# A four-sequence transformer tower: 28 row maxima beside the FFN instead of 20, and the value products of two attention steps issued together

## The edit

The products and reduces of 28 maxima of the next sequence now lie beside its predecessor's FFN (five per hidden chunk in the first four chunks, two in the last four), with two banks in turn throughout; the hidden sums use two banks from the fourth chunk on. The attention loop is left with 35 maxima, three a step at first; the first sequence, which has no FFN ahead of it, keeps its 21 and a list of its own, so its pass is taken out of the loop. In the attention loop the values of two steps are weighed together, behind the third transposed score of each even step; the last two steps are weighed singly. The turned maxima of a group come ahead of the turned outputs in bank 7, and some waits move with them. The diff, without the loop headers of SyncE, GpSimd and ScalarE, where the first sequence is taken out in the same way:

```diff
--- before.py
+++ after.py
@@ -28,12 +28,10 @@
 STK = MAXROW + 2
 SLOTS = 3
 MG = GH * NT
-FFN_MAX = MG + 4
-LEAD = FFN_MAX + 1
-ONE_BANK = 12
+FFN_MAX, FFN_FIRST = 28, 5
+LEAD, LEAD_0 = FFN_MAX + 1, MG + 5
 STEPS = NG * NT
 ATT_STEP = 10
-STACK = 6
 NARROW = 12
 WIDE = GH * NARROW
 LAST = STEPS - 2
...
@@ -173,14 +171,18 @@
         ODD, EVEN, LOW1, LOW2 = 5, 5, 0, 4
         SUM, UP, LOW_SUM = (0, 1, 6, 7), (2, 3, 4), (4, 7)
 
-        def max_bank(n, first=False):
-
-
-            if n < MG and first:
-                return 4 + n % 3
-            if n < FFN_MAX:
-                return 5 if n < ONE_BANK else 4 + n % 2
-            return 5 if n < LEAD else 3 + n % 3
+        def max_bank(n, lead):
+
+
+            if n >= lead:
+                return (4, 5, 3)[(n - lead) % 3]
+            if n == lead - 1:
+                return 5
+            return 5 - n % 2 if lead == LEAD else 4 + n % 3 if n < MG else 4 + n % 2
+
+        def up_bank(k):
+
+            return UP[k] if k < 3 else UP[(k - 3) % 2]
 
         def scoresT_bank(n):
 
...
@@ -507,7 +511,7 @@
                         if i == 0 and kb == 1 and g >= 1:
                             wait("pv_done", NT * g)
                             act.activation(attT[:, :], bank[6], ACT.Copy).then_inc(S["attT_made"], 1)
-                        if more and n in range(GH * ATT_STEP + 2, GH * ATT_STEP + 10, 2):
+                        if more and n in range(GH * ATT_STEP + 3, GH * ATT_STEP + 11, 2):
                             att_high(wait_next, (n - GH * ATT_STEP) // 2 - 1, ATT)
                         if i == 3 and s == ATT_STEP + 2:
                             turned_high(wait, 0, 0)
...
@@ -541,7 +545,7 @@
                     wait("hid_sum", k + 1)
                     if k >= GELUS:
                         wait("hid_l", k - GELUS + 1)
-                    act.activation(gelu[:, k % GELUS, :], bank[UP[k % 3]], ACT.Gelu, bias=b1_col[:, k:k + 1])\
+                    act.activation(gelu[:, k % GELUS, :], bank[up_bank(k)], ACT.Gelu, bias=b1_col[:, k:k + 1])\
                         .then_inc(S["gelu_made"], 1)
                     hidden_high(k)
                 if more:
...
@@ -678,12 +683,12 @@
                     bank[V[i // 2]][:, D * (i % 2):D * (i % 2 + 1)].rearrange("p (h d) -> p h d", d=HD),
                     v_bias[:, :].rearrange("p (h d) -> p h d", d=HD), ALU.add).then_inc(S["v_made"], 1)
 
-            def max_of(wait, n, first=False):
+            def max_of(wait, n, lead=LEAD):
 
                 g = n // MG
                 at = n % MG
                 wait("scores", n + 1)
-                dve.reduce_max(row_max[:, g % 2, at:at + 1], bank[max_bank(n, first)], axis=AX.X)\
+                dve.reduce_max(row_max[:, g % 2, at:at + 1], bank[max_bank(n, lead)], axis=AX.X)\
                     .then_inc(S["reduced"], 1)
 
             def max_low(wait, g):
...
@@ -728,16 +733,16 @@
             for i in range(NT):
                 values(first, i)
             for n in range(MG):
-                max_of(first, n, True)
+                max_of(first, n, LEAD_0)
             mix_low(seq_waits(dve, 0, 1), 0, MIX_FIRST)
             max_low(first, 0)
             mix_low(seq_waits(dve, 0, 1), 1, MIX_FIRST)
-            for n in range(MG, LEAD):
-                max_of(first, n)
+            for n in range(MG, LEAD_0):
+                max_of(first, n, LEAD_0)
             for n in (2, 3):
                 qk_low(first, n)
 
-            def sequence(b, more):
+            def sequence(b, more, lead=LEAD):
 
                 wait, wait_next = seq_waits(dve, b), seq_waits(dve, b, 1)
 
...
@@ -754,17 +759,20 @@
 
 
                 dve.wait_ge(ffn_l, 4)
-                for n in range(LEAD, NG * MG):
-                    max_of(wait, n)
-                    if n % MG == 2 and n > 2 * MG:
+                for n in range(lead, NG * MG):
+                    max_of(wait, n, lead)
+                    if n in (2 * MG + 5, 3 * MG):
                         max_low(wait, n // MG - 1)
-                    if n == 3 * MG - 1:
+                    if n == 3 * MG + 1:
                         normalise(0)
+                max_low(wait, NG - 1)
+                if more:
+                    att_mask(wait_next, 0, ATT)
                 normalise(1)
-                max_low(wait, NG - 1)
                 if more:
                     for k in range(NT):
-                        att_mask(wait_next, k, ATT)
+                        if k:
+                            att_mask(wait_next, k, ATT)
                         att_low(wait_next, k, ATT)
                 turned_low(wait, 0, 0)
                 if more:
...
@@ -860,7 +868,7 @@
 
                 hidden_low(0)
                 for k in range(NH - 1):
-                    beside = () if not more else range(3 * k, 3 * k + 3) if k < 4 else range(4 + 2 * k, 6 + 2 * k)
+                    beside = () if not more else range(FFN_FIRST * k, FFN_FIRST * (k + 1)) if k < 4 else range(12 + 2 * k, 14 + 2 * k)
                     for n in beside[:-1]:
                         max_of(wait_next, n)
                     hidden_low(k + 1)
...
@@ -898,7 +906,8 @@
                     for j in range(ND):
                         mix_low(seq_waits(dve, b, 2), j)
 
-            with dve.Fori(0, B - 1) as b:
+            sequence(0, True, LEAD_0)
+            with dve.Fori(1, B - 1) as b:
                 sequence(b, True)
             sequence(B - 1, False)
 
...
@@ -932,14 +941,18 @@
                                      onehotT[:, k, :], start=(k == 0), stop=(k == ND - 1))
                 last.then_inc(S["qg_sum"], 1)
 
+            def mix_part(wait, j, part, banks):
+                for k in range(NT):
+                    last = pe.matmul(bank[banks[j]][:, P * k:T], onehot[:, k, P * j:P * (j + 1)],
+                                     toep[part][:, 0:T - P * k], start=(part == 0 and k == 0),
+                                     stop=(part == 1 and k == NT - 1))
+                if part:
+                    last.then_inc(S["mix_sum"], 1)
+
             def mix_product(wait, j, banks=MIX):
                 wait("hot_made", NT)
                 for part in range(2):
-                    for k in range(NT):
-                        last = pe.matmul(bank[banks[j]][:, P * k:T], onehot[:, k, P * j:P * (j + 1)],
-                                         toep[part][:, 0:T - P * k], start=(part == 0 and k == 0),
-                                         stop=(part == 1 and k == NT - 1))
-                last.then_inc(S["mix_sum"], 1)
+                    mix_part(wait, j, part, banks)
 
             def ev_product(wait, i, banks=EV):
                 if i < ND:
...
@@ -1020,23 +1033,25 @@
                 for k in range(ND):
                     qk_half(n, k)
 
-            def scores_for_max(b, ahead, n, first=False):
+            def scores_for_max(b, ahead, n, lead=LEAD):
 
                 g, hd, i = n // MG, n // NT % GH, n % NT
-                buffers = 3 if first and n < MG or n >= LEAD else 1 if n < ONE_BANK or n == FFN_MAX else 2
+                buffers = 3 if n > lead + 1 or lead == LEAD_0 and n < MG else 1 if n == lead - 1 else 2
                 if n >= buffers:
 
                     seq_waits(pe, b, ahead)("reduced", n - buffers + 1)
                 if n % MG == 0:
                     pe.wait_ge(stack_in[g], b * 96 + (ahead * 96 + 96))
                 at = T * hd
-                pe.matmul(bank[max_bank(n, first)], q_stack[0:80, g % SLOTS, at + P * i:at + P * (i + 1)],
+                pe.matmul(bank[max_bank(n, lead)], q_stack[0:80, g % SLOTS, at + P * i:at + P * (i + 1)],
                           k_stack[0:80, g % SLOTS, at:at + T], start=True, stop=True).then_inc(S["scores"], 1)
 
             def turn_max(wait, g, after=0):
                 wait("reduced", after or MG * (g + 1))
-                if g >= 2:
-                    wait("att_out", g - 1)
+                if g == 2:
+                    wait("max_l", g)
+                if g == 3:
+                    wait("att_out", g - 2)
                 pe.transpose(bank[7 if g else 5][0:MG, 0:P], row_max[:, g % 2, :], ident[:, :])\
                     .then_inc(S["max_turned"], 1)
 
...
@@ -1069,30 +1084,33 @@
             first("v_made", NT)
             first("qk_l", 2)
             for n in range(MG):
-                scores_for_max(0, 0, n, True)
+                scores_for_max(0, 0, n, LEAD_0)
 
                 if n in (2, 4):
                     second("ev_made", n // 2)
                     ev_product(second, n // 2 + 1, EV_FIRST)
-                elif n in (7, 10):
-                    j = (n - 7) // 3
-                    second("ev_made", ND + j + 1)
-                    mix_product(second, j, MIX_FIRST)
+                elif n in (7, 8, 10, 11):
+                    j, part = divmod(n - 7, 3)
+                    if not part:
+                        second("hot_made", NT)
+                        second("ev_made", ND + j + 1)
```

(101 more changed lines are left out.)

## The program it belongs to

```python
h = token_layer(idx, v, Wk, Wq, Wv)                       # (4, 512, 256)
x = layernorm(h)
q, k, v = split_heads(x @ qkv_w.T + qkv_b)                # 16 heads of 16
scores = einsum('bhnd,bhmd->bhnm', q, k) / sqrt(16)
attn = softmax(scores, axis=-1)
h = h + einsum('bhnm,bmhd->bnhd', attn, v) @ out_w.T + out_b
y = layernorm(h)
g = gelu(y @ W1.T + scale * (y @ m1.T) + b1)              # m1, m2 from tokens 1 to 16 of y
h = h + g @ W2.T + scale * (g @ m2.T) + b2
```

## Baseline

| What | Value |
|---|---|
| median of the measured runs | 505.63 us |
| the profiled execution's own time | 501.12 us |
| its span in the trace | 499.4 us |
| PE (TensorE products) busy | 470.5 us, 94% |
| DVE (VectorE) busy | 333.4 us, 67% |
| ACT (ScalarE) busy | 276.2 us, 55% |
| L686, 256 row maxima on DVE | 164.3 us, 684 ns each |
| L503, 256 exponentials on ACT | 138.4 us, 604 ns each |
| L1033, 256 score products for the maxima on PE | 105.6 us |
| L1108, 256 transposed score products on PE | 101.8 us |
| L1119, value products on PE, 8 records a step | 69.0 us |
| granted TensorE clock, mean | 0.988 |

### Its profile

How to read it: one execution, slowest core, us unless ns; L and a number is a source line. 1 busy time by engine, 2 the same in 40 slices (tenths; PEclk the granted TensorE clock), 3 DMA queues, 4 the chain that set the end, 5 groups by cost and what they waited for, 6 DMA issues and landing times.

```text
span 499.4 us, 8201 instructions
## 1 busy us (share of the span) xinstructions
PE 470.5 (94%) x2664; PEld 329.5 (66%) x2664; DVE 333.4 (67%) x714; ACT 276.2 (55%) x493; POOL 63.0 (13%) x88
## 2 busy tenths in 40 slices
PE   4989699999999999999999999999999999997994
PEld 2977455575778855575778855575778855435784
DVE  3685878745877888745877888744877887714524
ACT  6664247675354377675354377675354377783440
POOL 4128000000300320000300320000300320001200
PEclk9999969999999999999999999999999999999999
DMA  7527114000350234000350234000350234000001
GB/s 222 190 41 87 43 22 66 3 2 22 71 57 1 42 66 64 1 1 21 71 55 0 41 66 64 1 1 21 71 55 0 41 67 65 3 1 2 0 1 42
DMA packets 14836, 21.12 MB, mean 42 GB/s; under 512 B 3168, under 2 KB 7136, under 8 KB 14816
## 3 DMA queue, kind: packets, MB, share of 16 engines
q1 hardware_dynamic: 14816, 20.87, 23.3%
HBM read 5.92 MB, written 2.10 MB: 16 GB/s over the span
## 4 chain that ended last, share of the span: by engine, by line
PE 77%; DVE 7%; DMA 5%; issue 3%; ACT 3%; SPq 3%; POOL 1%; DVEq 1%; POOLq 0%
PE bank L1108 11%; PE bank L1119 10%; PE bank L1033 10%; PE bank L1274 10%; PE bank L1285 10%; PE bank L913 7%; DMA q_stack<-qk_l 4%; PE bank L1014 4%; DVE row_max L686 3%; PE bank L939 2%; PE bank L949 2%; PE bank L997 2%; PE bank L931 2%; PE bank L1198 2%; SPq L270 1%
## 5 line engine op out<-in xcount | busy, mean ns | idle before, releaser
L686 DVE TENSOR_REDUCE row_max<-bank 128x1 f32<-128x512 f32 x256 | 164.3, 684 | 52.1 <-PE bank L1033 51.0
L503 ACT ACTIVATE probs<-bank 128x512 f32<-128x512 f32 x256 | 138.4, 604 | 72.5 <-PE bank L1108 71.9
L1033 PE MATMUL bank<-k_stack,q_stack 80*128 80x512 f32 x256 | 105.6, 420 | 3.8 <-DVE qk_l L670 1.7
L1108 PE MATMUL bank<-q_stack,k_stack 98*128 98x512 f32 x256 | 101.8, 433 | 0.3 <-ACT probs L503 0.2
L1108 PEld LDWEIGHTS bank<-q_stack,k_stack 98*128 98x128 f32 x256 | 46.5, 193 | 58.8 <-ACT probs L503 38.7
L1119 PE MATMUL bank<-probs,v_ext 128*32 128x512 f32 x512 | 69.0, 612 | 0.7 <-ACT probs L503 0.7
L1033 PEld LDWEIGHTS bank<-k_stack,q_stack 80*128 80x128 f32 x256 | 49.8, 195 | 23.8 <-DVE row_max L686 11.5
L1285 PE MATMUL bank<-w_h,hot 128*128 128x272 f32 x256 | 57.1, 289 | 0.0
L361 POOL TENSOR_TENSOR rstd<-var_eps,minus_half 128x2 f32<-128x2 f32 x16 | 11.7, 730 | 259.6 <-DVE var_eps L637 259.6
L1285 PEld LDWEIGHTS bank<-w_h,hot 128*128 128x128 f32 x256 | 43.6, 189 | 1.2 <-ACT hot L538 0.8
L1285 PE MATMUL bank<-w_l,hot 128*128 128x272 f32 x128 | 36.9, 288 | 0.0
(11 more groups left out here) (175 smaller groups left out, 758.5 us busy)
## 6 DMA issues: line engine op xcount, KB each, us to landing
k_stack<-qk_h SPq DMA_DIRECT2D x32, 128.0 KB, 3.9
q_stack<-qk_h SPq DMA_DIRECT2D x32, 128.0 KB, 4.9
k_stack<-qk_l SPq DMA_DIRECT2D x16, 128.0 KB, 4.4
q_stack<-qk_l SPq DMA_DIRECT2D x16, 128.0 KB, 5.3
out_dram<-h SPq DMA_DIRECT2D x16, 128.0 KB, 3.8
probs<-in_idx_dram SPq DMA_DIRECT2D x5, 256.0 KB, 3.3
probs<-in_wqkvT_dram SPq DMA_DIRECT2D x1, 768.0 KB, 6.4
probs<-in_w2T_dram SPq DMA_DIRECT2D x1, 768.0 KB, 9.4
```

Source lines behind the costliest of these rows:

```text
L503: act.activation(probs_ring[:, s % PROBS, i, :], bank[scoresT_bank(n)], ACT.Exp, scale=float(HD) ** -0.5).then_inc(S["exped"], 1)
L686: dve.reduce_max(row_max[:, g % 2, at:at + 1], bank[max_bank(n, first)], axis=AX.X)\
L1033: pe.matmul(bank[max_bank(n, first)], q_stack[0:80, g % SLOTS, at + P * i:at + P * (i + 1)], k_stack[0:80, g % SLOTS, at:at + T], start=Tr ...
L1108: pe.matmul(bank[scoresT_bank(n)], k_stack[0:STK, g % SLOTS, T * i + P * kb:T * i + P * (kb + 1)], q_stack[0:STK, g % SLOTS, T * i:T * (i ...
```

## On the chip

Slower: a run takes 3.4% more time than it did.

The changed kernel took 525.19 us in the median of five runs (519.47 to 532.14) against 505.63 us (503.2 to 510.14) for the kernel before; the ratio is 1.0335, with a 95% interval of 1.0266 to 1.0404. It is slower by some 17 us.

The account below looks back on a forecast made before the run. TensorE was taken to bound the kernel both in attention and in the FFN. From 505.6 us, 4.5 us off for paired value products, 3 off for VectorE's pacing and 1.2 on for FFN waits gave 499.3 us, range 495 to 504.5.

Parts of the forecast that it names:

- saving 4.5 us: Attention loop: pairing value products saves 0.12 to 0.25 us for each of 28 pairs, 3.4 to 7 us; 4.5 us taken.
- ScalarE's pace: Attention steps with three maxima: ScalarE's five exponentials between pairs take about 3.3 us, as TensorE's 14 products do; hence 4.5 us.
- at even cost: Eight products of 0.235 us move out of attention and into the FFN, three times, with no net cost.
- the end of VectorE's pacing: Attention steps 0 and 1: the 1.2 us loss to VectorE's reduces mostly goes, 1.0 us off in each of three sequences.
- crowded FFN chunks: First four FFN chunks get tight with two banks, adding 0.4 us of waits per sequence, 1.2 us in all.
- The FFN's term: FFN: eight more reduces bring VectorE to 23.5 us against TensorE's 25.9 us; it fits, with 0.4 us of waits per sequence.
- Attention's term: Attention steps 0 and 1: besides eight products leaving, 1.0 us of waits goes in each of three sequences, 3 us.
- The way to the other side: TensorE waits 0.5 us per pair for exponentials, crowded FFN chunks 1 us each for VectorE; about 509 us; slower, chance 0.12.

## Review

### Why the prediction was wrong

The prediction was 499.3 us, faster; the kernel took 525.19 us, slower by 3.4%. Its main cause is that the value products of two steps are issued as one block, which leaves VectorE idle beside each block and late after it: put into the kernel before, the block and the order that goes with it cost 15 us instead of saving 4.5 us. Three causes were measured. One on top of the other they are some 5 us for the first sequence taken out of the loop, 6 us for the 28 maxima with the new order, and 7 us for the blocks, together 18 us, against 17 and 19 us measured. They are not independent: the block costs 15 us with its order alone and 7 us behind everything else, and that difference was not taken apart.

**The largest cause is the block of 16 value products.** Put into the kernel before, together with the new order of turned maxima and turned outputs, it made 518.05 us of 502.89 us, 15 us. Taken by itself out of the changed kernel, with that order left in place, it brought 519.97 and 523.07 us, the changed kernel's executions at a high mean clock beside it, down to 513.9 us, 7 us. So 7 us are the block's own; how the 15 us divide between block and order is open. The prediction counted what the block does for TensorE, at least 0.12 us a pair and perhaps 0.25 us, and here it was even short: a block takes 1.85 us, with its entry and exit about 2.03 us, and two steps singly take 2 x 1.18 = 2.36 us, so it saves 0.33 us a pair. The step that failed is the one after it, that TensorE's saving is the kernel's saving, with only ScalarE's pace taken off. VectorE was never counted beside the block. Its two or three banks of scores are soon reduced, after which it idles 1.3 to 1.65 us, where single value products of 1.00 us left 0.58 us; and at 0.61 us a reduce it cannot make that up, so TensorE is held to 0.60 us for two products that need 0.47 us. Three pairs of steps went from 19.35 to 22.10 us. With half of each reduce left out, the loss of block and order fell from 15 to 7 us (503.64 us with them, 496.67 us without): VectorE's reduces are about half of it. In that run one pair of steps took 6.03 us with 17 products, against 6.11 us with 16 where the value products go singly, so the saving shows; the pairs that still lost had a wait of 1.06 us for the stack of group 3 and of 0.44 us behind VectorE's wait for the turned outputs. ScalarE's share was not measured by itself.

The Trainium skill ("TensorEngine Tiling (Array Packing)", Key Properties) says that changing the tiling mode drains TensorE. The traces agree as far as they go: each entry and exit of the 32-column products costs about 0.1 us over the ordinary pace.

**The second cause was not in the prediction at all: the first sequence is taken out of the loop.** In the kernel before with only this edit, VectorE stood still for 5.1 us at the one taken branch of its loop, and the kernel took 508.98 us against 504.7 us (ratio 1.0107, interval 1.0051 to 1.0163). In the changed kernel the same stop was 4.4 us. In the trace of before, VectorE's first reduce after the branch comes 1.09 us after the last instruction ahead of it, and the wait is for TensorE. By the Trainium skill ("Runtime: NRT & Kernel Launch", Instruction fetch mechanics) a taken branch whose target is outside the window of loaded pages has to fetch it before it goes on. The trace agrees in so far as VectorE has nothing to wait for in the 4.4 us and one packet of an instruction queue moves inside the stop, at 307.2 us; with only this edit on the kernel before it is the same, at 293.0 us. The kernel before, which branches back at the same place, has no such packet from 170 to 390 us and no stop. That this packet is what VectorE waited for is likely and not shown, and why the loop of before escapes it was not tried.

**The third is the 28 maxima.** With the value products singly but all else as changed, the kernel took 513.9 us, 11 us over before; 4 to 5 us of that are the stop at the branch. The prediction moved eight products from attention to the FFN at even cost, with 1 us off a sequence for the end of VectorE's pacing and 0.4 us on for crowded FFN chunks. The FFN's term was mis-sized: the FFN grew by 2.8 us a sequence, 1.9 us of work and 0.9 us besides, and the whole stretch outside attention by 3.1 us, from 55.9 to 59.0 us. Attention's term failed: 1.9 us of work left it and 1 us of waits was to go, yet in that run the second sequence's attention took 55.93 us instead of 56.51 us, first transposed score to first output product, and the fourth's 50.49 us instead of 50.56 us. Steps 0 and 1 took 4.34 us for 14 products that need 3.29 us, so of their 1.2 us of loss 1.05 us stayed, no longer by VectorE's pace but for 0.85 us just ahead of and in TensorE's wait for the stack of group 2. What took the gain are waits of TensorE in that second sequence, as the trace counts them 0.34 us for the stack of group 2, 0.75 us for the maxima of group 1 and 0.59 us for the turned maxima ahead of turned outputs. The first is met because the stack's transfer starts when it did before and takes 5.3 us for 128 KB, and with fewer products ahead of it TensorE comes to it sooner; the other two come of the new order.

**The clock took more.** In the changed kernel's profiled run TensorE's clock was at 0.50 in six stretches of 3 to 8 us, most of them just after or towards the end of a wait of TensorE, against one in the kernel before (60 to 71 us); the last microseconds of either kernel are left out of this count. One block took 3.57 us instead of 1.85 us in such a stretch. The mean clock fell from 0.988 to 0.968; if TensorE had had work all that time, that would be 0.020 x 527.4, about 11 us, an upper estimate, and for the runs near 520 us, with 0.984, about 2 us.

The way to the other side that the prediction named, 509 us by ScalarE idle beside the blocks and VectorE late in the FFN, had the right kind of mechanism in the wrong places. Its sum was wrong as well: 0.5 us in each of 28 pairs is 14 us and 1 us in each of four chunks of three sequences 12 us, which from 499.3 us gives about 525 us and not 509 us. That this is the measured time is luck, for the parts were others: the FFN lost 0.9 us a sequence and not 4 us, and the waits in attention that these runs show were mainly for VectorE and for transfers.

### What to carry to other kernels

Before two bursts on the busiest engine are joined, set the length of the joined burst against what its neighbours have in their banks, and the neighbours' spare time between bursts against the idle time that each burst gives them. At 1.85 us of burst against two or three banks of 0.61 us, the saving of 0.33 us a pair turned into a loss of 2.5 us over three pairs, a part of it by the order of waits that came with the bursts. Work moved off a stretch gives time only if nothing with a fixed arrival, such as a transfer asked for at a fixed point, lies in it; and a change that alters the loops should be measured with the loops' change alone.

### What the runs showed of the hardware that was not expected

- A loop of VectorE that runs twice instead of three times, with one copy of its body ahead of it, left VectorE idle for 3.8 to 5.1 us at its taken branch in the profiled execution of every kernel that had it; the kernels whose loop runs three times showed no such stop (1.09 us there, waiting for TensorE). From the second pass's start to the end of the third, no packet of an instruction queue shows in any of the four profiled executions with the loop of three passes (before: none from 170 to 390 us); those with one pass taken out show such packets there, one of them inside the stop.
- Sixteen value products in four column tiles take 1.85 us in one block and 1.00 us for eight, so 0.15 us is saved inside the block besides the entry and exit.
- Waits of TensorE of only 0.9 to 1.0 us ahead of such a block came with half clock in some sequences of the changed kernel and not in others (the block at 207.61 us, after a wait of 0.94 us, took 3.57 us; the one at 330.51 us, after a wait of 0.91 us, 1.86 us).
